# From the end of the feed-forward to the second attention: another order of the work, shared quantising, step functions in place of scans, and two pairs' rows loaded first

## The edit

- Quantising the hidden rows: DVE keeps two passes of the first batch and half of the third, and one pass of the second batch; ACT does the rest in ranges of 512 or 256 columns.
- The first batch goes ahead: its down products, norm, projections and three parts come before the second batch's norm. POOL makes the second batch's third parts.
- The one-hot matrices come from step functions that POOL writes, a product with ones on PE, and one DVE operation for each batch; no scans. The preparations for this (sums of lengths, the de-pooling product) lie beside the feed-forward.
- The rows of the first two pairs of the first batch are loaded by themselves, each group of terms as soon as its parts are stored, by SP and ACT; the other six pairs follow, and then the second batch is stored and loaded.
- `SHIFT_BY` gives POOL five of eight shifts (three before), DVE one (three before), ACT two (as before).
- `beta` is added to x by POOL ahead of the attention, so that the last step of the attention's norm is one DVE operation per tile.
- Operations on `unread` load ACT's function tables (Silu, Sqrt, Exp) ahead of their first use. `keep_busy` is defined and not called.

```diff
...
-TERM_RUNS = ((5, 1), (3, 2), (0, 3))
-
-HEADS_BY_POOL = (0, 1)
+TERM_RUNS = (((5, 1, 0), (3, 2, 1), (0, 2, 1), (2, 1, 2)), ((5, 1, 0), (3, 2, 1), (1, 2, 1), (0, 1, 2)))
+NRUN = 4
+FIRST_HEADS, OTHER_HEADS = slice(0, 2), slice(2, 8)
...
-SHIFT_BY = ("pool", "act", "dve", "dve", "pool", "act", "pool", "dve")
+SHIFT_BY = ("pool", "act", "pool", "pool", "pool", "act", "pool", "dve")
...
+        def load_run(queue, b, w, run, done, some=slice(0, HP)):
+
+            first, n, newest = run
+            for m in range(newest + 1):
+                if b == 0:
+                    queue.wait_ge(parts_stored[w][m], 16)
+                else:
+                    queue.wait_ge(parts_stored[0][0], (1 + 6) * 16)
...
+        def store_part(queue, b, w, n):
+
+            queue.wait_ge((s["part1_ready"], s["part2_ready"], s["part3_ready"])[n], 2 * b + w + 1)
+            queue.dma_start(parts_dram[b, w, :, n if w == 0 else 2 - n].rearrange("a d h n -> (d h) a n"),
+                            part[:, w, n, b * S:(b + 1) * S]).then_inc(parts_stored[0][0] if b else parts_stored[w][n], 16)
...
+            for n in range(3):
+                for w in range(2):
+                    store_part(sp, 0, w, n)
+            for run in TERM_RUNS[0]:
+                load_run(sp, 0, 0, run, heads_loaded[0], FIRST_HEADS)
+            load_run(sp, 0, 1, TERM_RUNS[1][1], heads_loaded[0], FIRST_HEADS)
+            load_run(sp, 0, 1, TERM_RUNS[1][3], heads_loaded[0], FIRST_HEADS)
+            for w in range(2):
+                for run in TERM_RUNS[w]:
+                    load_run(sp, 0, w, run, heads0_rest, OTHER_HEADS)
+            sp.wait_ge(heads0_rest, 4 * NRUN * 16)
+            for n in range(3):
+                for w in range(2):
+                    store_part(sp, 1, w, n)
+            for k in range(NRUN):
+                for w in range(2):
+                    load_run(sp, 1, w, TERM_RUNS[w][k], heads_loaded[1])
...
+            def keep_busy(n):
+
+                for _ in range(n):
+                    pe.matmul(bank[5], lhsT=ident_bf[:, :], rhs=wguT[:, 0:512], start=True, stop=True)
...
+                if u == 3:
+                    pe.wait_ge(s["len_ready"], 1)
+                    pe.matmul(bank[1][0:SC, 0:B], lhsT=cst("tri", SC)[:, 0:SC], rhs=lens_f[:, :], start=True, stop=True)
+                    pe.matmul(bank[1][0:SC, B:nb], lhsT=cst("ones", SC)[:, 0:SC], rhs=trilens, start=True, stop=True).then_inc(s["cs_psum"], 1)
...
+                if b:
+                    pe.wait_ge(s["dep_ready"], 1)
+                    pe.wait_ge(s["hqa_ready"], 2)
+                else:
+                    pe.wait_ge(s["hq_ready"], 1)
                 for t in range(TB * b, TB * b + TB):
+                    if t == 2:
+                        pe.wait_ge(s["hqa_ready"], 1)
...
+            pe.wait_ge(loaded["wqkv1"], 144)
+            down_products(0)
+            pe.wait_ge(s["step_ready"], 2)
+            for b in range(B):
+                pe.matmul(bank[6 + b][0:SC, :], lhsT=ones_bf[:, :], rhs=step[:, b, :], start=True, stop=True).then_inc(s["cum_psum"], 1)
+            pe.wait_ge(var_ready, 7)
+            transpose_y(3, (0,))
+            down_products(1)
+            project_q1(0)
+            pe.wait_ge(s["onehot_ready"], 2)
+            project_v1(0)
+            pe.wait_ge(var_ready, 8)
+            transpose_y(3, (1,))
+            project_q1(1)
+            project_v1(1)
             pe.wait_ge(s["vpad_ready"], 4)
...
+            pe.wait_ge(s["resid1_ready"], 4)
...
-                    pe.wait_ge(heads_loaded[b], (2 if b == HEADS_BY_POOL[0] else 4) * len(TERM_RUNS) * 16)
-                    if b == HEADS_BY_POOL[0]:
-                        pe.wait_ge(heads0_by_pool, 2 * len(TERM_RUNS) * 16)
+                    pe.wait_ge(heads_loaded[b], 4 * NRUN * 16)
+                elif hp == FIRST_HEADS.stop and b == 0:
+                    pe.wait_ge(heads0_rest, 4 * NRUN * 16)
...
+                link(act.activation(csq[:, :], ctx_sb[:, b, :], ACT.Square, accum_out=csum[:, b:b + 1]))
+            act.activation(csum[:, :], csum[:, :], ACT.Sqrt, scale=1.0 / CTX, bias=cst("eps", SC)).then_inc(s["csq_ready"], 1)
+            act.activation(unread[:, 0:2], clips[:, :], ACT.Silu)
...
+            act.activation(unread[:, 2:4], clips[:, :], ACT.Sqrt)
+            act.wait_ge(s["dep_psum"], 1)
+            copy(depool[:, :, :], bank[4][0:SC, 0:B * D].rearrange("p (b d) -> p b d", b=B)).then_inc(s["dep_ready"], 1)
...
+            hb = hf[:, :, S:2 * S]
+            act.wait_ge(s["act_ready"], 3)
+            for c in range(NFC):
+                last = act.activation(hb[:, c, :], hb[:, c, :], ACT.Identity, scale=act_sc[:, 1, 1:2])
+            last.then_inc(s["scaled_ready"], 1)
+            act.wait_ge(s["rounded_ready"], 1)
+            for c in range(NFC):
+                last = act.activation(hq[:, c, 2 * P:S], hf[:, c, 2 * P:S], ACT.Identity, bias=cst("unmagic"))
+            last.then_inc(s["hqa_ready"], 1)
...
+                act.activation(hb[:, c, :], hb[:, c, :], ACT.Relu, bias=cst("unmagic128")).then_inc(s["scaled_ready"], 1)
+
+            def quantised(c):
...
+            for c in range(NFC):
+                from_zero(c)
+            quantised(0)
+            deviation(3, 0)
+            quantised(1)
+            quantised(2)
+            copy_yT(3, 0)
+            first_parts(0)
+            second_parts(0)
+            load_run(act, 0, 1, TERM_RUNS[1][0], heads_loaded[0], FIRST_HEADS)
+            deviation(3, 1)
+            load_run(act, 0, 1, TERM_RUNS[1][2], heads_loaded[0], FIRST_HEADS)
+            copy_yT(3, 1)
+            first_parts(1)
+            second_parts(1)
             act.wait_ge(s["vpad_ready"], 2)
             for b in range(B):
                 act.wait_ge(s["v1_psum"], b + 1)
                 copy(vpad[:, b * TB:(b + 1) * TB, :, 0:DH8], bank[6 + b].rearrange("p (t h d) -> p t h d", t=TB, h=H16)).then_inc(s["vpad_ready"], 1)
+            act.activation(unread[:, 4:6], clips[:, :], ACT.Exp)
...
-            for run in TERM_RUNS:
-                load_run(pool, *HEADS_BY_POOL, run, heads0_by_pool)
+            pool.wait_ge(loaded["wqkv1"], 144)
...
+            link(pool.tensor_scalar(wraps, ends, 0.0, float(S), ALU.is_le, ALU.mult))
+            link(pool.tensor_tensor(ends, ends, wraps, ALU.add))
+            pool.tensor_scalar(valid, ends[:, 0:B], 1.0, None, ALU.is_ge)
+            pool.tensor_scalar(begin, ends[:, 0:B], -1.0, None, ALU.add)
+            for b in range(B):
+                last = pool.tensor_scalar(same[:, b, :], ends[:, B + SC * b:B + SC * (b + 1)], ends[:, b:b + 1], None, ALU.is_equal)
...
+            pool.wait_ge(s["times_ready"], 1)
+            link(pool.tensor_scalar(times, times, 1.0, None, ALU.is_equal))
+            link(pool.tensor_tensor(valid, valid, times, ALU.mult))
+            for b in range(B):
+                pool.tensor_scalar(step[:, b, :], cst("iota_l", SC), begin[:, b:b + 1], valid[:, b:b + 1], ALU.is_ge,
+                                   ALU.mult).then_inc(s["step_ready"], 1)
+
+            def add_beta(b):
+                xs = x[:, TB * b:TB * (b + 1), :]
+                pool.wait_ge(y_ready, 3 * NT + TB * (b + 1))
+                pool.tensor_tensor(xs, xs, beta[:, :].unsqueeze(1).to_broadcast([P, TB, D]), ALU.add)
...
+                pool.tensor_tensor(part[:, w, 2, S:2 * S], resid[:, w, S:2 * S], part[:, w, 1, S:2 * S],
+                                   ALU.subtract).then_inc(s["part3_ready"], 1)
+            add_beta(1)
...
+                if u == 1:
+                    dve.wait_ge(s["cs_psum"], 1)
+                    dve.tensor_copy(ends, bank[1][0:SC, 0:nb]).then_inc(s["ends_ready"], 1)
+                elif u == 5:
+                    dve.wait_ge(s["same_ready"], 1)
+                    dve.tensor_reduce(times, same, AX.X, ALU.add).then_inc(s["times_ready"], 1)
...
+            dve.wait_ge(s["act_ready"], 3)
+            h0, h1 = hf[:, :, 0:S], hf[:, :, S:2 * S]
+            link(dve.tensor_scalar(h0, h0, act_sc[:, 1, 1:2], QMAX, ALU.mult, ALU.min))
+            dve.tensor_scalar(h0, h0, -QMAX - 1.0, MAGIC, ALU.max, ALU.add).then_inc(s["rounded_ready"], 1)
+            dve.wait_ge(s["rounded_ready"], 1)
+            dve.tensor_scalar(hq[:, :, 0:2 * P], hf[:, :, 0:2 * P], MAGIC, None, ALU.subtract).then_inc(s["hq_ready"], 1)
+            dve.wait_ge(s["scaled_ready"], 1)
+            dve.tensor_scalar(h1, h1, QMAX, MAGIC, ALU.min, ALU.add).then_inc(s["rounded_ready"], 1)
...
+            add_down(0)
+            stats3(0)
+            norm_rows(3, 0)
+            for b in range(B):
+                dve.wait_ge(s["cum_psum"], b + 1)
+                dve.scalar_tensor_tensor(onehot[:, b, :], bank[6 + b][0:SC, :], 1.0, cst("place", SC).to_broadcast([SC, S]), ALU.max,
+                                         ALU.is_equal).then_inc(s["onehot_ready"], 1)
+            add_down(1)
+            residual(0, 0)
+            residual(0, 1)
```

(125 more changed lines are left out.)

101 lines of the change are left out of this document (29 added, 72 removed).

## The computation

```python
# third: x = x + ffn(layernorm(x))
h = act_fake_quant(silu(gate) * up, clip)        # scale from the largest |h| of all
x = x + h @ weight_fake_quant(w_down).T
# fourth: x = x + attn(layernorm(x))
q, k, v = (heads(y @ W.T) for W in (Wq, Wk, Wv))
a = softmax((q @ k.T) * d ** -0.5 * dist_w)
x = x + layernorm(a @ v) * ln_gamma + ln_beta
# fifth: x = x + depool(layernorm(x), ctx, lens)
bidx = cumsum(patch_lens) - 1
boundary_mask = zeros.at[bidx].set(1)
plug = clip(cumsum(boundary_mask) - 1, 0, plen - 1)
out = depool[plug] + rmsnorm(h) @ W_in.T + b_in
```

## Baseline

| what | value |
|---|---|
| time, median of 3 (range) | 405.15 us (404.46 to 406.02) |
| time of the profiled execution | 404.94 us |
| its span | 403.1 us |
| PE busy | 337.4 us (84%) |
| DVE busy | 312.2 us (77%) |
| ACT busy | 205.8 us (51%) |
| POOL busy | 77.9 us (19%) |
| granted TensorE clock, mean | 0.896 |
| granted clock, 128 to 152 us / 152 to 166 us / 166 to 288 us | 0.64 / 0.51 / 0.99 |

### Profiler output for the unedited kernel

How to read it: one execution, slowest core, us unless ns; L and a number is a source line. 1 busy time by engine, 2 the same in 40 slices (tenths; PEclk the granted TensorE clock), 3 DMA queues, 4 the chain that set the end, 5 groups by cost and what they waited for, 6 DMA issues and landing times.

```text
span 403.1 us, 6713 instructions
## 1 busy us (share of the span) xinstructions
PE 337.4 (84%) x2341; PEld 211.7 (53%) x2341; DVE 312.2 (77%) x887; ACT 205.8 (51%) x372; POOL 77.9 (19%) x88
## 2 busy tenths in 40 slices
PE   8979876885242652999999999998789999999996
PEld 3523453653101330767666666665465455455995
DVE  5899787497778879989989899995956764665664
ACT  4776734555152150878878787786134444442000
POOL 5600002231000030222322323221004811100000
PEclk9999998899555585799999999999668999999999
DMA  8200000000000067991000000000000000000001
GB/s 234 94 1 2 0 2 0 1 2 2 0 0 0 1 153 175 155 275 29 2 2 2 2 2 2 0 2 3 0 2 0 0 2 0 1 2 0 2 2 52
DMA packets 10935, 12.11 MB, mean 30 GB/s; under 512 B 1580, under 2 KB 9751, under 8 KB 10519
## 3 DMA queue, kind: packets, MB, share of 16 engines
q1 hardware_dynamic: 10247, 10.68, 10.6%
q0 software_dynamic: 224, 0.79, 1.1%
q10 hardware_dynamic: 432, 0.23, 0.3%
HBM read 9.59 MB, written 2.10 MB: 29 GB/s over the span
## 4 chain that ended last, share of the span: by engine, by line
PE 63%; DVE 23%; ACT 5%; DMA 4%; issue 2%; POOL 1%; SPq 0%; DVEq 0%; ACTq 0%; POOLq 0%
PE psum L642 14%; PE psum L748 12%; PE psum L764 7%; PE psum L657 7%; PE psum L632 4%; DVE ring L1440 3%; PE psum L716 2%; DMA big<-qk_parts 2%; DVE y L1164 2%; PE psum L405 2%; PE psum L416 2%; PE psum L435 2%; DVE stats L1147 2%; PE psum L733 2%; PE psum L362 1%
## 5 line engine op out<-in xcount | busy, mean ns | idle before, releaser
L1440 DVE CUSTOM_DVE_ANT_0 ring<-psum,const 128x512 f32<-128x512 f32 x128 | 80.6, 685 | 6.8 <-PE psum L632 6.8
L1003 ACT ACTIVATE big<-psum 128x512 f32<-128x512 f32 x128 | 69.1, 593 | 14.5 <-PE psum L642 13.0
L642 PE MATMUL psum<-const,ring 128*128 128x128 f32 x512 | 67.5, 282 | 0.0
L642 PEld LDWEIGHTS psum<-const,ring 128*128 128x128 f32 x512 | 56.3, 143 | 14.2 <-issue 10.2
L748 PE MATMUL psum<-big,arena 128*128 128x512 f32 x112 | 50.9, 595 | 0.1
L1107 POOL TENSOR_SCALAR ring<-ring,tmax 128x512 f32<-128x512 f32 x48 | 33.3, 693 | 90.8 <-DVE tmax L1440 90.8
L836 ACT ACTIVATE big<-psum 128x512 f32<-128x512 f32 (+3 forms) x34 | 21.7, 642 | 25.1 <-PE psum L571 8.7
L1056 ACT ACTIVATE sg<-psum 128x512 f32<-128x512 f32 x28 | 16.7, 597 | 31.3 <-PE psum L748 31.3
L995 ACT ACTIVATE ring<-ring,tmax 128x512 f32<-128x512 f32 x32 | 23.1, 722 | 17.2 <-DVE tmax L1440 17.2
L657 PE MATMUL psum<-big,vpad 128*32 128x256 f32 x512 | 30.9, 382 | 0.5 <-ACT big L1003 0.5
L748 PEld LDWEIGHTS psum<-big,arena 128*128 128x128 f32 x112 | 19.8, 190 | 20.3 <-issue 20.3
(11 more groups left out here) (249 smaller groups left out, 575.0 us busy)
## 6 DMA issues: line engine op xcount, KB each, us to landing
arena<-in_w SPq DMA_DIRECT2D x2, 1024.0 KB, 14.6
qk_parts<-arena SPq DMA_DIRECT2D x12, 128.0 KB, 5.2
big<-qk_parts SPq DMA_DIRECT2D x6, 192.0 KB
big<-qk_parts SPq DMA_DIRECT2D x6, 128.0 KB
x<-in_x SPq DMA_DIRECT2D x2, 256.0 KB, 3.8
out_x<-x SPq DMA_DIRECT2D x2, 256.0 KB, 2.3
const<-in_const SPq DMA_DIRECT2D x1, 486.5 KB
wqkv<-in_wqkv SPq DMA_DIRECT2D x2, 192.0 KB, 4.3
```

The costliest lines, as they stand in the source:

```text
L642: last = pe.transpose(bank[4 + i % 3][:, k * P:(k + 1) * P], tw[:, i % 8, k * P:(k + 1) * P], ident)
L1003: act.activation(pT[:, pair % 2, i % 2, :, (j // 2) * P:(j // 2 + 1) * P], bank[4 + i % 3].rearrange("p (k n) -> p k n", k=4), ACT.Exp, sc ...
L1440: dve.tensor_tensor_reduce(out=tw[:, i % 8, :], in0=bank[i % 4], in1=cst("dist")[:, at:at + S], scale=1.0, scalar=-3.0e38, op0=ALU.mult, o ...
```

## Timing with the edit

New time over old: 0.9745, so faster.

| | before | after |
|---|---|---|
| time, median | 404.96 us | 394.88 us (394.13 to 395.26) |
| ratio, 95% interval | | 0.9745 (0.9721 to 0.977) |
| time of the profiled execution, its span | 404.94, 403.1 us | 395.03, 393.2 us |
| DVE / ACT / POOL busy | 312.2 / 205.8 / 77.9 us | 286.0 / 212.3 / 112.4 us |

A forecast was written before the change was run, and what follows sets the result against it. The prediction took the first batch's rows and DVE's one-hot work, ending together at 159 us, as the bound where the change acts. Gains of 7 + 0.8 + 1.4 = 9.2 us gave 396.0 us, range 391.8 to 400.5.

The forecast's parts named there:

- Both must go: Ahead of the second attention's first scores: rows' load and DVE's one-hot scans end together at 159 us; a gain needs both gone.
- First batch's third parts 3.6 us earlier: Before the rows' load: shared quantising, norm and projections not behind the second batch, and hidden table load bring 3.6 us.
- The first batch ahead of the second: First batch's norm and projections no longer behind the second batch; counted within the 3.6 us, no size of its own.
- The load 5.5 us in place of 9.07: Rows' load after the third parts: a quarter of the bytes, same issues and wait for the last store; 5.5 us.
- The second batch's projections wait on ACT behind two load issues; values near 152 us.: Before the first scores: second batch's projections wait on ACT; values and residuals ready near 152 us, so no more gain taken.
- 0.8 us from DVE's two shifts fewer: In the attention, PE busy 118.70 of 122 us: DVE freed of two shifts gives back 0.8 of the other 3.3 us.
- 1.4 us at the attention's end: At the attention's end: one 0.69 us addition per batch goes, 1.4 us gained.
- The way to the other side: In the attention: one late POOL shift on PE's chain in each of 16 pairs costs 11 us, giving 407 us; slower 0.04.

## Looking back

### Why the prediction was right, and which of its terms were off

The prediction was 396.0 us; the kernel took 394.88. The main cause of the gain is the wait ahead of the second attention's first scores: the first score product comes at 150.38 us where it came at 158.92, 8.54 of the span's 9.9 us. It came from several parts at once, since there two things had ended within 0.3 us of each other, the load of the rows (158.78 us) and DVE's one-hot work with its two scans (159.04 us). The main mechanism was as forecast, with other terms off. That the sum came within 1.1 us is partly luck: the first score product came 1.5 us earlier than forecast, and 0.8 us forecast for the attention didn't come.

- **"Both must go"**, the wait for all rows and the scans. Right, and shown from the changed kernel's side: with the first scores again waiting for all eight pairs' rows, the attention's last transposes came 6.6 us later, 5.4 us without what arose ahead of the edit; with the scans' work back on DVE, they came 7.6 us later and the time was 403.6 us, nearly that of the kernel before. Each undoes most of the gain alone. The first run keeps the new loads, 28 issued one after another by SP; with the old 12 loads the loss would be near 3.6 us, by an estimate from the rows' 14.5 us behind the third parts before. That each alone would have brought next to nothing to the kernel before follows from its trace and wasn't run.
- **First batch's third parts 3.6 us earlier.** They end 4.81 us earlier, 139.45 for 144.26. The table load and the new small operations are in 0.98 us of it, by which DVE starts quantising earlier (0.7 forecast). DVE reaches the first batch's down products another 2.3 us earlier, since ACT does two and a half of the six passes that DVE did; with all passes on DVE again the last transposes came 2.0 us later. The other 1.5 us lie between the down products and the third parts: PE's first projections took 2.50 and not 3.78 us on the chain, at a mean granted clock of 0.74 from 134 to 137 us (0.50 before, also over its projections from 137.1 to 140.9 us). This was not in the sum, and it is partly chance: in four edited kernels with the same work up to there they took 2.13 to 3.13 us, and the third parts ended at 138.91 to 140.68 us, 3.6 to 5.4 us earlier than before.
- **The first batch ahead of the second,** which the sum counted as a part of these 3.6 us. It moved the third parts, but not the start: with the old order of the batches the third parts came 2.7 us later (some 1.5 us by the order itself), the first score product 0.4 us earlier, and the time was 393.28 us, no longer than with the new order.
- **The load 5.5 us in place of 9.07.** Too long an estimate, and not what decided. With the old order of the batches the rows end last, and there they are complete 7.7 us after the third parts, where the kernel before needed 14.5 us; the forecast, with the store's landing and POOL's issue ahead of the load left as they were, came to about 11 us. The wait for the last store to land (3.86 us on the chain before) is gone from the chain in that run; SP's issues stand in its place until 147.91 us, and 1.90 us for the last load. Stores land in a median of 2.1 us after, 5.2 before.
- **"The second batch's projections wait on ACT behind two load issues; values near 152 us."** The time was near (150.33), the reason was wrong. ACT's load issues (139.44 to 141.67 us) lay in the time in which the second batch's statistics, norm and transposes were still running; ACT's next copy, at 142.91 us, waited for PE. What held the second batch was DVE, which takes it after the third parts, and PE's clock: its projections took 3.79 us at a granted clock of 0.50 (143.56 to 147.35 us), where in the kernel before, close behind the first batch's, they took 1.99 us (from 142.45 us). With PE kept busy by products that nobody reads in the gap ahead of them, they took 2.00 us, the first score product came 1.9 us earlier and the kernel took 391.19 us.
- **0.8 us from DVE's two shifts fewer.** This term missed: from the first score product to the last transposes it is 115.94 us after and 115.88 before. The mechanism was right: with the old division of the shifts in the changed kernel this stretch is 1.1 us longer. In the kernel before, four pairs near the attention's end (236.22 to 265.74 us) took 7.38 us each, not 7.19, and behind the attention's start it took 103.32 us; the changed kernel takes 102.77 us. But the change lost 0.6 us at the start, 13.17 us to the first product with the values in place of 12.56. There the second sixteen transposes took 2.42 us on the chain, against 1.99 before, at a granted clock of 0.54 from 152 to 159 us. It isn't the shifts: with the old division the start took 13.18 us, and in the runs with all rows waited for, with quantising on DVE and with PE kept busy 12.54 to 12.56 us, all three with the new division.
- **1.4 us at the attention's end,** two additions of 0.69 us fewer. Right in these two profiles: from the last transposes to the second batch's normed rows for the last sub-layer (the products that transpose them) 23.17 us before, 21.78 after. It isn't safe at this size: in the six edited kernels, with the same norm, this took 21.98 to 22.48 us, and PE's products stood on the chain there in place of DVE's norm.
- **The way to the other side,** one of POOL's shifts on PE's chain in each pair, 407 us: it didn't happen. POOL's five shifts end in time, and nearly all pairs take 7.19 us, as most did before, 2.00 + 1.86 + 0.54 + 1.99 + 0.22 + 0.58 of PE on the chain.

The granted clock is a common thread of what was off. In these traces it is at its lower level (0.50, 1.2 GHz) after a stretch with little work for PE and rises with work: 0.50 over the second batch's projections, behind 5 us with 0.88 us of PE work, 1.00 from 142 to 148 us when that gap was filled. The Trainium skill states the same in TensorE: Matmul & The Clock Gate, Part 1: the throttled state is the default, and activity releases it. The same section calls the warm-up run-variable; the first projections' 2.13 to 3.13 us in five profiles agree. The tail, the same code in all eight profiles but for the norm in the kernel before, took 124.7 to 128.3 us, and whether the edits or chance moved it was not tested. From 14 to 24 us into the tail the clock is 0.84 in the changed kernel and 0.50 with the old division of the shifts; from 24 to 34 us it is 0.72 and 0.94, and the second tail was the shorter by 2.1 us.

### What to carry to other kernels

Where two waits end together, price the change by what happens if only one goes: here either of them, put back into the changed kernel, returned 5.4 us or more of the 8.5 (less, by the estimate above, with the old loads). After such a change ask what ends last next, and give it its own estimate from rows: DVE taking the second batch later and PE's clock after a gap held the new start, not the loads. Compare experiments by points inside the trace when an unchanged stretch moves by some 3 us between profiles, and look at how far a point moves ahead of the edit: here by up to 1.2 us.

### What the runs showed of the hardware that was not expected

- DVE's comparison of 77x512 (a `tensor_scalar` with one tensor as its source) took 0.48 us in the kernel before. With the one-hot work put back into the changed kernel it took 1.39 and 1.37 us beside POOL's subtraction and addition of two tensors. The Trainium skill, SBUF — State Buffer, Who interferes with whom, says that such DVE operations can take a pair of ports that GpSimd shares, and that the second to start then waits for the whole instruction of the first; this trace agrees as far as it goes: POOL had started first both times, and the comparison ended 0.28 us after POOL's operation. DVE's operation with two tensors as its sources was slow there too, 1.52 us beside POOL and 0.75 us without.
- POOL's comparison with a product, 77x512 to bf16, took 2.83 us each, where its shift of 128x512 (a product and an addition) takes 0.69 us. DVE's quantising ran beside it, and with ACT's share of the quantising given back to DVE it took 2.56 us; whether the operation or its neighbours cost the time was not separated. It was hidden behind the quantising.
